# Graph network, second layer: two PSUM banks shared in turn, and new leads for the stages of the edge pipeline

**Profile.** The page is one execution under the profiler, slowest core; times in us unless marked ns, Lnnn a source line. Parts: engine busy times, 40 slices in busy tenths (PEclk is TensorE's granted clock), DMA queues, the critical chain, the costliest instruction groups (busy, mean ns, idle before and its releaser), DMA issues. The chain is left out here.

```text
span 3203.4 us, 54240 instructions
## 1 busy us (share of the span) xinstructions
PE 2738.5 (85%) x16778; PEld 2462.2 (77%) x16778; DVE 1969.2 (61%) x5259; ACT 718.7 (22%) x2123; POOL 1670.3 (52%) x1770
## 2 busy tenths in 40 slices
PE   4999999999999999699996777878787788777877
PEld 2887778888888888699995777777777777777776
DVE  7667666666667777267775455555555555555555
ACT  2232232323322322112221111111111111111111
POOL 1556566566665666501112555555655556556653
PEclk8999999999999999899997889888988888888988
DMA  6999999999999999378885322223222322232221
GB/s 225 316 323 312 316 329 322 326 329 310 297 317 302 307 307 309 104 280 288 284 283 165 86 68 68 69 69 78 68 70 68 77 69 69 68 78 69 71 68 49
DMA packets 452697, 609.73 MB, mean 190 GB/s; under 512 B 82024, under 2 KB 378681, under 8 KB 439818
## 3 DMA queue, kind: packets, MB, share of 16 engines
q10 hardware_dynamic: 237795, 282.85, 27.2%
q1 hardware_dynamic: 130472, 174.19, 17.2%
q0 software_dynamic: 84144, 149.09, 16.3%
HBM read 377.77 MB, written 228.11 MB: 189 GB/s over the span
## 5 line engine op out<-in xcount | busy, mean ns | idle before, releaser
L1418 POOL DMA_INDIRECT f_y<-y_table,b_rec x894 | 854.1, 955 | 599.1 <-DVE f_msg L1482 326.2
L444 POOL DMA_INDIRECT placed<-message,slots_now x784 | 772.3, 985 | 529.7 <-ACT message L606 319.7
L528 PEld LDWEIGHTS g_bank<-quad_ring,front_work 128*128 128x128 f32 x6272 | 882.1, 191 | 144.3 <-issue 141.9
L528 PE MATMUL g_bank<-quad_ring,front_work 128*128 x6272 | 947.6, 304 | 49.5 <-issue 28.4
L1479 DVE TENSOR_TENSOR f_msg<-e_bank,f_y 128x256 f32<-128x256 f32 x447 | 186.6, 417 | 648.9 <-remote 340.6
L761 DVE SCALAR_TENSOR_TENSOR front_work<-g_bank,quarter_node,front_work 128x512 f32<-128x512 f32 x784 | 529.3, 743 | 45.3 <-remote 21.7
L1608 PE MATMUL e_bank<-f_msg,f_hot 128*126 128x160 f32 x1788 | 418.5, 330 | 64.9 <-issue 40.9
L1603 PE MATMUL e_bank<-f_msg,f_hot 128*126 128x160 f32 x1788 | 429.0, 323 | 21.8 <-issue 21.7
L1591 PE MATMUL e_bank<-fc,b_hidden 100*128 100x192 f32 x1788 | 423.6, 365 | 2.1 <-issue 2.1
L1608 PEld LDWEIGHTS e_bank<-f_msg,f_hot 128*126 128x126 f32 x1788 | 325.2, 211 | 85.2 <-issue 50.0
L1603 PEld LDWEIGHTS e_bank<-f_msg,f_hot 128*126 128x126 f32 x1788 | 331.0, 209 | 31.1 <-issue 30.9
(11 more groups left out here) (236 smaller groups left out, 2542.1 us busy)
## 6 DMA issues: line engine op xcount, KB each, us to landing
products<-g ACTq DMA_DIRECT2D x49, 2560.0 KB
quad_ring<-products ACTq DMA_DIRECT2D x98, 1280.0 KB
big<-placed SPq DMA_DIRECT2D x49, 1458.0 KB, 7.1
front_work<-in_e_t SPq DMA_DIRECT2D x784, 64.0 KB
b_lengths<-length_parts ACTq DMA_DIRECT2D x447, 45.0 KB
placed<-zeros SPq DMA_DIRECT2D x24, 648.0 KB
f_y<-y_table,b_rec POOLq DMA_INDIRECT x894
placed<-message,slots_now POOLq DMA_INDIRECT x784
```

The source lines that it names most:

```text
L444: pool.indirect_dma_start(v.placed[:, :], bass.IndirectOffsetOnAxis(slots_now[tile // SET % SLOT_SETS][:, tile % SET:tile % SET + 1], 0), ...
L528: last = pe.matmul(bank_now[:, n * D:n * D + D], spread[batch % SPREADS][:, j, q * P:q * P + P], ring[:, bass.ds(slot + j, 1), :].rearrang ...
L1418: pool.indirect_dma_start(f_y[:, tile % Y_RING, :], None, v.y_table[:, :], bass.IndirectOffsetOnAxis(b_rec[b % REC_RING][:, j, 0:1], 0)).t ...
```

**Old kernel.**

| what | value |
|---|---|
| median of 3 executions | 3203.73 us (3202.82 to 3215.8) |
| profiled execution: time, span | 3205.09 us, 3203.4 us |
| granted TensorE clock, mean of the span | 0.926 |
| TensorE busy (PE), weight loads (PEld) | 2738.5 us (85%), 2462.2 us (77%) |
| VectorE (DVE), ScalarE (ACT), GpSimd (POOL) busy | 1969.2 us (61%), 718.7 us (22%), 1670.3 us (52%) |

**Task.**

```python
h = relu(edge_length_embedded @ W_fc1 * (1.0 / sqrt(10))) * sqrt(2)     # 10 -> 100 per edge
w = h @ W_fc2 * (1.0 / sqrt(100))                                       # 100 -> 192 per edge
w0, w1, w2, w3 = w[:, :64], w[:, 64:128], w[:, 128:160], w[:, 160:192]
y0, y1 = l0[edge_src], l1[edge_src]                                     # gathered node rows
m0 = w0 * y0 * e0
m1 = (w1 * y0)[:, :, None] * e1[:, None, :]
m2 = (w2 * e0)[:, :, None] * y1
m3 = w3 * einsum('eud,ed->eu', y1, e1) / sqrt(3)
s0, s1, s2, s3 = [segment_sum(m, edge_dst, N) / 4 for m in (m0, m1, m2, m3)]
o0 = (s0 @ W_l2_00 + s3 @ W_l2_10) * a / sqrt(96)
o1 = (s1 . W_l2_01 + s2 . W_l2_11) * a / sqrt(96)
x  = layernorm(x + concat(si0 + 0.5 * o0, si1 + 0.5 * o1))
```

**Change tried.** The two banks that held a half's product (bank 0) and a block's transposes (bank 1) are now both used by both, in turn: each step of TensorE writes one of them, by the step's parity. The three uses in three steps are the first half, the second half and the transposes. The first half waits for the second half of the block before, the second half for the copies of the transposes of four blocks back in the numbering (two steps back in the program), the transposes for the first half two steps back. All leads grow: hide and rectify from 14 to 21, radial from 10 to 17, add_up from 8 to 14, so that a radial product goes three pairs ahead of the sums and no longer two, weigh from 8 to 15, select from 9 to 16, the transposes from 6 to 9. On ScalarE the copy of the sums comes at lead 12, two steps behind TensorE's lead 14, and the copy of the transposes at lead 8, one step behind TensorE's 9; both had TensorE's own lead. The number and size of all instructions are the same.

```diff
@@ -1298,7 +1298,11 @@
         target_idx = [v.sb(f"e_target_idx{k}", [P, 1], I32, local) for k in range(U)]
         bank = [v.ps(f"e_bank{k}", [P, 512], local) for k in range(8)]
         p_hid, p_w, p_sum = bank[0:2], bank[2:4], bank[4:8]
-        p_bhid, p_trans, p_res, p_rad, p_acc = bank[0], bank[1], bank[2], bank[3:6], bank[6:8]
+        HIDE_LEAD, TURN_LEAD = 21, 9
+        BETWEEN = (HIDE_LEAD - TURN_LEAD) // 3
+        p_bhid = lambda b, c: bank[(3 * b + c + HIDE_LEAD) % 2]
+        p_trans = lambda b: bank[(3 * b + 2 + TURN_LEAD) % 2]
+        p_res, p_rad, p_acc = bank[2], bank[3:6], bank[6:8]
         y_in = [v.sem(f"y_in{k}", local) for k in range(Y_RING)]
         hid_full = v.sem("hid_full", local)
         hid_done = v.sem("hid_done", local)
@@ -1523,7 +1527,7 @@
                 dve.tensor_copy(third_first[:, 0:SUB], v.ident[0:GROUP, GROUP - SUB:GROUP])
                 dve.tensor_copy(third_first[:, SUB:], v.ident[0:GROUP, 0:GROUP - SUB])
                 localise(0)
-                unrolled(dve, ALL, BODY, (9, select), (8, weigh), (0, group_end(finish)))
+                unrolled(dve, ALL, BODY, (16, select), (15, weigh), (0, group_end(finish)))
 
             def slow_vector(dve):
                 dve.memset(msg[:], 0.0).then_inc(zeroed, 1)
@@ -1575,9 +1579,11 @@
                         b = pair // BPP
                         if c == 0:
                             pe.wait_ge(lengths_in[b % LENGTHS_RING], 48 * (b // LENGTHS_RING) + 48)
-                        if b or c:
-                            pe.wait_ge(hid_done, b * 2 + c)
-                        pe.matmul(p_bhid[0:100, 0:HALF], v.fc1_parts[:], b_lengths[b % LENGTHS_RING][:, c * HALF:(c + 1) * HALF], start=True, stop=True).then_inc(hid_full, 1)
+                        if c == 0 and b:
+                            pe.wait_ge(hid_done, b * 2)
+                        if c == 1 and b > BETWEEN:
+                            pe.wait_ge(turned_taken, b - BETWEEN)
+                        pe.matmul(p_bhid(b, c)[0:100, 0:HALF], v.fc1_parts[:], b_lengths[b % LENGTHS_RING][:, c * HALF:(c + 1) * HALF], start=True, stop=True).then_inc(hid_full, 1)
                     return at
 
                 def radial(i, k):
@@ -1619,14 +1625,15 @@
 
                 def turn(i, q, b):
                     pe.wait_ge(sums_taken, b + 1)
-                    if b:
-                        pe.wait_ge(turned_taken, b)
+                    pe.wait_ge(hid_done, min(2 * (b + BETWEEN) + 1, 2 * SMALL_BLOCKS))
+                    if b + BETWEEN >= SMALL_BLOCKS:
+                        pe.wait_ge(turned_taken, b - 1)
                     pe.sem_inc(passed_pe, 1)
                     level, turned = block_sums[b % 2][:, 0, :], block_sums[b % 2][:, 1, :]
-                    pe.transpose(p_trans[:, 0:GROUP], level[:, 0:128], level_last[:])
-                    pe.transpose(p_trans[:, GROUP:2 * GROUP], turned[:, 0:128], v.ident[0:GROUP, 0:GROUP])
-                    pe.transpose(p_trans[:, 2 * GROUP:3 * GROUP], level[:, V:D], level_last[:])
-                    pe.transpose(p_trans[:, 3 * GROUP:4 * GROUP], turned[:, V:D], third_first[:]).then_inc(sums_turned, 1)
+                    pe.transpose(p_trans(b)[:, 0:GROUP], level[:, 0:128], level_last[:])
+                    pe.transpose(p_trans(b)[:, GROUP:2 * GROUP], turned[:, 0:128], v.ident[0:GROUP, 0:GROUP])
+                    pe.transpose(p_trans(b)[:, 2 * GROUP:3 * GROUP], level[:, V:D], level_last[:])
+                    pe.transpose(p_trans(b)[:, 3 * GROUP:4 * GROUP], turned[:, V:D], third_first[:]).then_inc(sums_turned, 1)
 
                 def combine(i):
                     whole, last = sums_t[i % 2], last_t[i % 2]
@@ -1640,7 +1647,7 @@
                     pe.matmul(p_res[0:GROUP, 128:D], last[:, 0, :], v.w_post[:, 384:416], start=False, stop=False)
                     pe.matmul(p_res[0:GROUP, 0:S], last[:, 1, :], v.w_post[:, 416:480], start=False, stop=True).then_inc(combined, 1)
 
-                unrolled(pe, ALL, BODY, (14, hide(0)), (10, radial), (8, add_up), (14, hide(1)), (6, block_end(turn)), (3, group_end(combine)))
+                unrolled(pe, ALL, BODY, (HIDE_LEAD, hide(0)), (17, radial), (14, add_up), (HIDE_LEAD, hide(1)), (TURN_LEAD, block_end(turn)), (3, group_end(combine)))
 
             def slow_tensor(pe):
                 pe.sem_inc(sums_ready, U)
@@ -1690,7 +1697,7 @@
                         if c == 0 and b >= HIDDEN_RING:
                             act.wait_ge(rad_full, (b - HIDDEN_RING + 1) * BPP)
                         act.wait_ge(hid_full, b * 2 + c + 1)
-                        act.activation(b_hidden[b % HIDDEN_RING][:, :, 64 * c:64 * c + 64], p_bhid[0:100, 0:HALF].rearrange("h (p j) -> h j p", j=TPB), ACT.Relu).then_inc(hid_done, 1)
+                        act.activation(b_hidden[b % HIDDEN_RING][:, :, 64 * c:64 * c + 64], p_bhid(b, c)[0:100, 0:HALF].rearrange("h (p j) -> h j p", j=TPB), ACT.Relu).then_inc(hid_done, 1)
                         if c == 1:
                             for at_b in opening.get(b, (b + LENGTHS_RING,)):
                                 if at_b < SMALL_BLOCKS:
@@ -1708,8 +1715,8 @@
                     act.wait_ge(sums_turned, b + 1)
                     if i >= 2:
                         act.wait_ge(combined, i - 1)
-                    act.copy(sums_t[i % 2][:, :, nodes], p_trans[:, GROUP - SUB:2 * GROUP].rearrange("p (s n) -> p s n", s=4))
-                    act.copy(last_t[i % 2][:, :, nodes], p_trans[:, 3 * GROUP - SUB:3 * GROUP + SUB].rearrange("p (s n) -> p s n", s=2)).then_inc(turned_taken, 1)
+                    act.copy(sums_t[i % 2][:, :, nodes], p_trans(b)[:, GROUP - SUB:2 * GROUP].rearrange("p (s n) -> p s n", s=4))
+                    act.copy(last_t[i % 2][:, :, nodes], p_trans(b)[:, 3 * GROUP - SUB:3 * GROUP + SUB].rearrange("p (s n) -> p s n", s=2)).then_inc(turned_taken, 1)
 
                 def root(i, q, b):
                     if q or not i or i % PART:
@@ -1718,7 +1725,7 @@
                     act.wait_ge(v.spread_ready, i // PART)
                     act.activation(v.deviation[:, groups], v.variance[:, groups], ACT.Sqrt).then_inc(v.root_ready, 1)
 
-                unrolled(act, ALL, BODY, (14, rectify(0)), (8, block_end(take_sums)), (14, rectify(1)), (6, block_end(take_turned)), (0, block_end(root)))
+                unrolled(act, ALL, BODY, (HIDE_LEAD, rectify(0)), (12, block_end(take_sums)), (HIDE_LEAD, rectify(1)), (8, block_end(take_turned)), (0, block_end(root)))
 
             def slow_scalar(act):
                 act.sem_inc(hidden_ready, 2)
```

**Effect.** Faster: a run takes 0.51% less time than it did.

With the change the kernel takes 3192.85 us (3190.96 to 3197.45, 10 executions) against 3208.67 us of the kernel before in the same comparison: a ratio of 0.9949, 95% interval 0.9936 to 0.9962, 16 us. On a second chip, beside two of the experiments, it measured 0.9935 (0.9913 to 0.9956). It is faster, as forecast, but by 16 us, where 39 us (3203.73 less 3165) were forecast.

A forecast was written before the change was run, and what follows sets the result against it. The prediction took TensorE, least idle and held up by interruptions, to set the pace of layer 1's edge stage. Only the 40 us before the sums counted as gain, later copies nothing: from 3203.73 to 3165 us, range 3095 to 3222 us.

The forecast's parts named there:

- a third radial pair in flight: Edge stage of layer 1: VectorE three pairs ahead gives 3.2 us more cover, saving 40 us of TensorE's idle time before sums.
- strongest way to no gain: Interruptions reappear at the next wait, ScalarE gating the sums more tightly; costs 35 us in 149 blocks, 3239 us.
- The part that was to stay: TensorE before a lengths matmul: most of the 154 us waiting for ScalarE to read the bank was expected to stay.
- The direction: Whole kernel: faster by over 0.5% 0.62, within 0.5% 0.25, slower by over 0.5% 0.13.

**Why the prediction was right in its direction and wrong in its size.**

**The main cause of the outcome.** The change gains 0.5 to 0.65% because TensorE, which sets the pace of the edge stage, stands idle less: 232 instead of 263 us in the same 1250 us, by one profile of each. With the pace of the blocks, 9.38 us each where it was 9.55, that is 1.74 us of idle time in a block instead of 2.01, or 39 us less in 148 blocks. The stage became 16 us shorter and not 39, because TensorE was busy 7.64 us in a block instead of 7.54, 14 us in 148 blocks, and because the deeper pipeline takes 9 us more to start and to end. 39 - 14 - 9 are the 16 us that were measured.

The saving comes from the leads taken together; no one part of them was found to make it. It stays when the third radial pair is undone (ratios 0.9965 and 0.9938), or the sharing of the banks (0.9966, on one chip alone); with ScalarE's copies put back it measured 0.9929 on one chip and an unclear 0.9982 on another. It is not there when only the lengths' halves are moved out of the transposes' step (0.9993), or when a third pair and an earlier weighing are added and the halves keep their step (0.9986), both against 0.9935 of the whole change on the same chip. The idle times agree on that chip: 1.82 us in a block for the change, 2.03 and 2.02 us for these two.

What the kernels with a gain share, and these two lack, is more than one thing. In all but one of them the halves have other steps than the transposes, the transposes follow the sums by five or six steps and no longer by two, the combination follows the transposes by six steps of lead and no longer by three, and the weighing is at lead 15 or 16. The exception has close transposes, moved halves and a third pair and gained 0.3%, as much as the others on its chip. So the moved halves stand in every kernel that gained, and need something beside them. A third pair can be that, going by the exception, which was not measured on the chip of the two kernels without a gain; where the third pair is undone it is something else, and whether that is the distance of the transposes, that of the combination or the lead of the weighing stays open, since none of these was tried alone. The rows do not decide it: beside the kernel with only the halves moved, the change has 19 us less before the lengths and 9 us less before the transposes and the combination, on the same chip.

**The step that failed** was that a third radial pair in flight would take 40 us of TensorE's idle time before the sums, a little under half of the 97 us that stand there in 149 blocks (84 us in 129), and that these 40 us were the whole gain in time. Taking the pair away left the gain where it was (0.9965 and 0.9938). Three things were wrong in it.

The pair covers a wait for VectorE's weighing, and only 22 of the 84 us were that; 61 us were "issue", a wait for nothing that the profile shows. In the kernels with two pairs this wait is 22 to 40 us, and with three it is gone from the sums, with 2 to 8 us of it now before the radial product, which by the program waits for the same weighing. The "issue" part went its own way: the idle time before the sums is 48 us in the change and also 48 us in the kernel with only the halves moved, which has no third pair, while two kernels that do have one stand at 77 us (ScalarE's copies put back) and at 114 us (the halves in their old step).

Idle time of one row was then taken for time of the stage. The transposes and the combination went from 1 to 59 us and the lengths' products from 177 to 118 us, so the 36 us that went before the sums say little of the total. That the total, 39 us in 148 blocks, is near the 40 us of the forecast is luck. The forecast had named this as its strongest way to no gain, that interruptions reappear at the next wait; a part of it came true, though ScalarE did not gate the sums: its later copy shows as 1.8 us before them.

Last, idle time was taken for time one for one. The longer busy time of a block and the longer start and end, 14 and 9 us, stood in the sum at nothing.

**The clock, which the sum left out.** These are the two rows, busy time of the engines, granted clock and DMA share in 1900 to 3150 us, of before and then of after:

```profile
1900.00:3150.00 1250.00, 987.39 (x5946) 936.42 (x5946) 679.84 (x2374) 222.49 (x649) 741.51 (x776) 0.88 0.29 70
```

```profile
1900.00:3150.00 1250.00, 1017.89 (x6067) 971.76 (x6066) 684.74 (x2403) 223.47 (x663) 761.82 (x788) 0.87 0.29 71
```

The granted clock of the span went from 0.926 to 0.919. The traces have it at two levels, 2.4 and 1.2 GHz, so the share at the lower one is twice what is missing from 1: 475 us before and 516 us after. By the clock's records 13 us of the increase lie ahead of the first gather, in the layer that was not changed, and 28 us in the stage of the change (380 and 408 us). At half speed these are worth up to 14 us, an estimate that takes TensorE to be at work all through them. That is as much as the busy time of the blocks grew, so the clock may be the whole of that growth, but it is not shown to be: on the chip where four variants ran, the kernel without the third pair had the fewest us at the lower level in the window, 311 against 338 to 359, and still the longest busy time of a block, 7.68 us against 7.64 and 7.65.

The Trainium skill, "TensorE: Matmul & The Clock Gate", Part 1, says that the clock is throttled by default and that activity releases it, so less idle time could be expected to give a higher clock. No run here shows that. The mean clock rose in no kernel; it fell by 0.006 for the change (0.923 to 0.917 on one chip), stayed (0.927 beside 0.928) without the third pair on another, where the idle time of a block was 1.77 us all the same, and fell by 0.004 with a third pair and the halves in their old step, whose idle time of 2.02 us was that of before. So the total of TensorE's idle time did not tell the clock.

**The part that was to stay.** The forecast left the 154 us of waits of the lengths' products for ScalarE as they were, since each wait hangs on the relu by the same number of steps. The idle time before these products fell, "issue" included, from 177 to 118 us, and in every variant to between 87 and 137 us, even with the separate banks (106 us). So counting the steps of one chain was not enough. That ScalarE's queue meets its other waits in another order with every change of leads is a likely reason, but no run singles it out.

**The direction** was right, with a chance of 0.62 given to over 0.5% faster, and the measured 0.51% stands just at that border; the time of 3192.85 us lies inside the range of 3095 to 3222 us. It was the size, 16 us where 39 us were said, that was off, and the part of the change that was to bring it.

**What to carry to other kernels.**

When engines are coupled by leads and semaphores, idle time before one kind of instruction isn't a saving that waits to be taken. First ask which part of it is the wait that the change covers (here 22 of 84 us). Then add up the idle time of the pacing engine over all its rows, per unit of work, and expect part of any row's saving to reappear at another row (here 1 to 59 us). Work out what the deeper pipeline adds at its start and end, and look at the busy time of a unit of work too. Change leads modulo the period of the pattern (which stages share a step) as knowingly as their distance, and test them together: on one chip two parts of the change gained nothing clear (0.9993 and 0.9986) and the whole of it gained 0.65%.

**What the runs showed of the hardware that was not expected.**

The long stops of VectorE and ScalarE, which the waits call "remote", are waits for TensorE's own signals, that arrive late and in bursts. Of VectorE's 87 such waits before the weighing in 1900 to 3150 us, 86 (373 of 377 us) ended within 0.2 us after a record of the radial product's semaphore, and all 98 of ScalarE's before the relu within 0.2 us after one of the lengths' semaphore. A stretch of the timeline of the changed kernel, 2601 to 2609.5 us (start, length, engine, line, operation; in brackets the idle time before it):

```profile
2601.97 0.81 PE L1597 MATMUL e_bank<-fc,b_hidden 100*128 100x192 f32 x4
...
2603.72 0.33 PE L1586 MATMUL e_bank<-b_lengths,fc_parts 96*100 96x384 bf16 x1
2603.88 0.81 PE L1597 MATMUL e_bank<-fc,b_hidden 100*128 100x192 f32 x4
...
2608.13 0.38 PE L1645 MATMUL e_bank<-w_post,sums_t 128*126 128x128 f32 x2 [0.95 <-issue]
...
2608.26 0.42 DVE L1483 TENSOR_TENSOR f_msg<-e_bank,f_y 128x256 f32<-128x256 f32 x1 [5.37 <-remote]
2608.28 0.49 ACT L1700 ACTIVATE b_hidden<-e_bank 100x384 f32<-100x384 f32 x1 [6.98 <-remote]
```

VectorE waits for the radial product of 2601.97 and ScalarE for the lengths' product of 2603.72, both shown as long done, and both go on at once, 0.02 us apart. The records of the semaphores in the same trace, laid beside the end of the matmul that raises each:

```
signal of              matmul's end   semaphore raised   later by
radial product         2602.78        2608.14            5.4
sums of a pair         2603.88        2608.23            4.4
lengths' half          2604.04        2608.26            4.2
radial product         2604.70        2608.32            3.6
sums of a pair         2605.78        2608.41            2.6
a block's transposes   2606.22        2608.47            2.3
```

Six signals of matmuls that ended over 3.4 us came within 0.33 us. The matmuls and the records are paired here by their order in this stretch; over the whole span some records are missing (382 of them for 447 radial products). The Trainium skill, "Perfetto Trace Analysis", section "Tensor Engine Instruction (MATMUL, LD_WEIGHTS)", says that a matmul's end in the profile is estimated, and that the semaphore is pushed only when PSUM has acknowledged all its bytes; the trace agrees that the two are apart, here by up to 5.4 us. TensorE itself paused in the same stretch, for 0.95 us before the third matmul of the group's combination, at 2608.13 us, where the program waits for nothing. What holds the signals and TensorE back no run here shows. In the window of 1250 us VectorE's "remote" waits rose with the change from 288 to 377 us and those of ScalarE's relu from 400 to 524 us: a busier TensorE did not signal sooner.
